# Two-head attention inside a fused embedding, attention and expert block: 64-row matmuls in groups of three steps

### What does this kernel compute?

```python
h = jnp.concatenate([_L0_tok_ref(x, W), _L0_txt_ref(x_txt, ...)], axis=1)      # (16, 1101, 128)
h = h + attention(_layernorm(h))
h = h + ffn(_layernorm(h))

def attention(x):                       # 8 heads, K = 64
    q, k, v = (jnp.einsum('bsd,hdk->bhsk', x, w) for w in (wq, wk, wv))
    scores = jnp.einsum('bhsk,bhtk->bhst', q, k) / sqrt(64)
    probs = jax.nn.softmax(scores, axis=-1)
    o = jnp.einsum('bhst,bhtk->bhsk', probs, v)
    return concat_heads(o) @ head_kernel

def ffn(x):                             # 2 groups of 4 experts, 2 chosen in one group
    h_shared = swiglu(flat @ shared_in_w.T)
    out_shared = h_shared @ shared_out_w.T + shared_out_b
    h_expert = swiglu(flat @ expert_in_w.T)
    routed = cnt @ expert_out_bias
    for e in range(8):
        routed = routed + comb[:, e:e + 1] * (h_expert @ expert_out_weight[e].T)
```

### What does the change do?

Three steps become a group. TensorE's order in a group is: the scores of its three steps and the maxima, then the weighted sums of the three steps of the group before, then the units. Scores and maxima are now made from 64-row matmuls, one head in partitions 0 to 63 and the other in 64 to 127, issued in turn: 4 per head and step in place of 2, and the maxima 1 per head as before, with a contraction of 64 rows in place of 128. High and low parts of both heads lie in one buffer each (`q_hi`, `q_lo`, `k_hi`, `k_lo`), so each projected chunk is copied by one instruction of 128 partitions in place of four of 64, and its low part is made by one in place of two. One reduction takes the maxima of both heads where their banks are neighbours. All banks but `o_ps` (7) form one ring that scores, maxima and units take from in their order of issue. The exponentials have 6 buffers. The plan places units by groups, not by steps.

```diff
-LANES = 4
-SB = 3
-NP = 3
+BANKS = 7
+NP = 6
+
+GROUP = 3
+GROUPS = ALL // GROUP
...
+def row_phase(item, g):
+
+    out, n = [], len(item.maxima[g])
+    for i in range(GROUP):
+        if item.attn:
+            out.append(("score", GROUP * g + i))
+        out += item.maxima[g][i * n // GROUP:(i + 1) * n // GROUP]
+    return out
+
+
+class Banks:
...
+                for u in row_phase(item, g) + item.sums[g] + item.units[g]:
+                    key = (item.b, u)
+                    n = 2 if u[0] in ("score", "max") else 1
+                    ks = [(at + i) % BANKS for i in range(n)]
+                    at += n
...
-        def score(seg, b, s):
+        def score(b, s):
             p, c, t = cut(s)
+            r = p % 2
             if s % STEPS == 0:
                 pe.wait_ge(max_loaded, 64 * (PAIRS * b + p + 1))
+            wait_banks(b, ("score", s))
             c0, cw = CHUNKS[c]
             n = rows(t)
+            for m, (keys, asks) in enumerate(((k_hi, q_hi), (k_hi, q_lo), (k_lo, q_hi), (None, q_max))):
+                for i in range(2):
+                    half = slice(64 * i, 64 * i + 64)
+                    k = k_one[half, 0:n] if keys is None else keys[r][half, t * P:t * P + n]
+                    mm = nc.tensor.matmul(work[0:n, banks.of[b, ("score", s)][i], 0:cw], k,
+                                          asks[r][half, c0:c0 + cw], start=(m == 0), stop=(m == 3))
+                    if m == 3:
+                        mm.then_inc(scores_ready, 1)
+
+        def maximum(b, u):
...
             for i in range(2):
-                h = 2 * s + i
-                wait(pe, probs_ready, 2 * ALL * b + h - SB + 1)
-                o = scores[0:n, h % SB, 0:cw]
-                nc.tensor.matmul(o, k_a[p % 2][i][:, t * P:t * P + n], q_a[p % 2][i][:, c0:c0 + cw],
-                                 start=True, stop=False)
-                nc.tensor.matmul(o, k_b[p % 2][i][:, t * P:t * P + n], q_b[p % 2][i][:, c0:c0 + cw],
-                                 start=False, stop=True).then_inc(scores_ready, 1)
-
-        def weigh(seg, it, b, s):
+                half = slice(64 * i, 64 * i + 64)
+                mm = nc.tensor.matmul(work[0:n, banks.of[b, u][i], 0:cw], q_hi[r][half, j * P:j * P + n],
+                                      k_hi[r][half, c0:c0 + cw], start=True, stop=True)
+            mm.then_inc(max_filled, 1)
+
+        def weigh(b, s):
...
-        def step(seg, it, b, s):
-            units = seg.at[s]
-            if seg.attn:
-                score(seg, b, s)
-            if s == 0 and seg.ends:
-                weigh(seg, it, b - 1, ALL - 1)
-            if seg.attn and s > 0:
-
-                early = len(units) // 2 if s % NT else 0
-                for u in units[:early]:
-                    unit(seg, it, b, u)
-                units = units[early:]
-                weigh(seg, it, b, s - 1)
-            for u in units:
-                unit(seg, it, b, u)
+        def group(item, b, g):
+            for u in row_phase(item, g):
+                if u[0] == "score":
+                    score(b, u[1])
+                else:
+                    maximum(b, u)
+            if item.post and g == 0:
+                for s in range(ALL - GROUP, ALL):
+                    weigh(b - 1, s)
+            if item.attn and g > 0:
+                for s in range(GROUP * (g - 1), GROUP * g):
+                    weigh(b, s)
+            for u in item.sums[g] + item.units[g]:
+                unit(b, u)
...
+            if kb == ka + 1:
+                nc.vector.tensor_reduce(part_max[0:n, :, j, c:c + 1], work[0:n, ka:ka + 2, 0:keys], AX.X,
+                                        ALU.max).then_inc(max_taken, 1)
+            else:
+                nc.vector.tensor_reduce(part_max[0:n, 0, j, c:c + 1], work[0:n, ka, 0:keys], AX.X, ALU.max)
+                nc.vector.tensor_reduce(part_max[0:n, 1, j, c:c + 1], work[0:n, kb, 0:keys], AX.X,
+                                        ALU.max).then_inc(max_taken, 1)
```

More of the change, by code:

```diff
@@ L51 @@
 NEST, SEG = 16, 8
-LANES = 4
-SB = 3
-NP = 3
[L56 to L60, removed]
+BANKS = 7
+NP = 6
+GROUP = 3
+GROUPS = ALL // GROUP
+PAIR = STEPS // GROUP
+PROJ = [1, 1, 2, 2, 2, 3, 3, 3, 4]
+STATS, NORMAL, TURN, GATE, WEIGHTS, COUNT = 4, 5, 6, 8, 9, 10
+LOAD_X = 11
+EMBED = 20
+MAXROW = 7
+STORE = 34
 PAUSE = ("pause",)
@@ L95, in maxima, with is_last_x, job, put @@
 def maxima(p):
[L98 to L106, removed]
+    return [("max", p, j, c) for j in range(NT) for c in range(NC)]
+def is_last_x(u):
+    return u[0] == "up" and u[2:] == (1, u[3], 1)
 def load(u):
-    return LOAD["upx" if u[0] == "up" and u[2:] == (1, u[3], 1) else u[0]]
+    return LOAD["upx" if is_last_x(u) else u[0]]
 def plan(attn, post, prep):
[L114 to L122, removed]
+    at = [[] for _ in range(GROUPS)]
+    used = [list(BASE) if attn else [0, 0, 0] for _ in range(GROUPS)]
+    def job(g, name):
+        used[g][1] += JOB[name]
+    def put(g, u):
+        at[g].append(u)
+        used[g] = [a + b for a, b in zip(used[g], load(u))]
         if u[0] == "sum":
             for part in range(DIV):
[L125 to L128, removed]
+                job(g + 1 + part // 2, "invert")
+            job(g + 2, "scale")
     def fill(units, first, last, weights):
@@ L137, in place @@
         def place(level):
-            s, backlog, places = first, 0, []
+            g, backlog, places = first, 0, []
             for u in units:
-                while s <= last and (u == PAUSE or weighted(used[s]) + backlog >= level):
-                    backlog = max(0, backlog + weighted(used[s]) - level)
-                    s += 1
+                while g <= last and (u == PAUSE or weighted(used[g]) + backlog >= level):
+                    backlog = max(0, backlog + weighted(used[g]) - level)
+                    g += 1
                     if u == PAUSE:
                         break
-                if s > last:
+                if g > last:
                     return None
                 if u != PAUSE:
-                    places.append((s, u))
+                    places.append((g, u))
                     backlog += weighted(load(u))
@@ L152, in fill @@
         while place(level) is None:
-            level += 2
-        for s, u in place(level):
-            put(s, u)
+            level += 4
+        for g, u in place(level):
+            put(g, u)
     if attn:
         for q in range(PAIRS * NC - 1):
-            put(NT * (q + 1) + 2, ("sum", q))
+            put(GROUP * (q + 1), ("sum", q))
     if post:
-        put(1, ("sum", PAIRS * NC - 1))
+        put(0, ("sum", PAIRS * NC - 1))
         for j in range(NT):
             put(PROJ[j], ("proj", j))
-        for g in range(3):
-            job(PROJ[3 * g + 2] + 1, "statistics")
-            put(TURN + g, ("turn2", g))
+        for n in range(3):
+            job(PROJ[3 * n + 2], "statistics")
+            put(TURN, ("turn2", n))
         job(STATS, "moments")
         put(GATE, ("gate",))
-        job(GATE + 1, "rank")
+        job(GATE, "rank")
         job(WEIGHTS, "weights")
-        put(WEIGHTS + 2, ("count",))
+        put(COUNT, ("count",))
     if prep:
         put(EMBED, ("turnx",))
[L174 to L180, removed]
+        for n in range(2):
+            put(EMBED + 1, ("embed", n))
+            job(EMBED + 1, "statistics")
+        job(EMBED + 1, "moments")
+        for n in range(3):
+            put(EMBED + 4, ("turn1", n))
     for p in range(PAIRS):
@@ L183, in plan @@
             nxt = (p + 1) % PAIRS
[L184 to L187, removed]
+            for u in projections(nxt):
+                put(PAIR * p, u)
+            fill(maxima(nxt), PAIR * p + 1, PAIR * p + MAXROW, EVEN_MAX)
+            put(PAIR * p + MAXROW, ("maxrow", nxt))
     if attn:
-        fill([("v", 1, j) for j in range(NT)], MAXROW, 2 * STEPS - 3, EVEN_V)
+        fill([("v", 1, j) for j in range(NT)], PAIR - 1, 2 * PAIR - 2, EVEN_V)
     if prep:
-        fill([("v", 0, j) for j in range(NT)], EMBED + 15, ALL - 2, EVEN_V)
+        fill([("v", 0, j) for j in range(NT)], EMBED + 5, GROUPS - 2, EVEN_V)
     if post:
@@ L198, in plan, with __init__ @@
                 units += [("shared", t), ("expert", t, 0), ("expert", t, 1)]
-        fill(units, WEIGHTS + 3, STORE - 2, EVEN_POST)
+        fill(units, COUNT, STORE - 1, EVEN_POST)
     return at
[L203 to L215, removed]
-            for u in units:
[L217 to L229, removed]
+class Item:
+    def __init__(self, b):
+        self.b = b
+        self.attn, self.post, self.prep = 0 <= b < B, b >= 1, b < B - 1
+        at = PLANS[self.attn, self.post, self.prep]
+        self.maxima = [[u for u in us if u[0] == "max"] for us in at]
+        self.sums = [[u for u in us if u[0] == "sum"] for us in at]
+        self.units = [[u for u in us if u[0] not in ("max", "sum")] for us in at]
@@ new lines, with __init__ @@
```

(195 more changed lines are left out.)

236 lines of the change are left out of this document (91 added, 145 removed).

### What did one profiled run look like?

One profiled execution on the slowest core, in us unless ns is written; L12 is line 12 of the kernel. 1 busy time (PEld: TensorE's weight loads), 2 busy tenths in 40 slices (PEclk: granted clock), 3 DMA queues, 4 the chain that ended last, 5 costly groups with the idle time before them and its releaser, 6 DMA issues. The chain is left out here.

```text
span 5123.3 us, 75838 instructions
## 1 busy us (share of the span) xinstructions
PE 4931.4 (96%) x25829; PEld 3212.1 (63%) x25829; DVE 3809.5 (74%) x8495; ACT 2666.4 (52%) x6408; POOL 2800.9 (55%) x1611
## 2 busy tenths in 40 slices
PE   5999999999999999999999999999999999999997
PEld 3556666666666666666666666666666666666666
DVE  5667778777776777778777777777867777777765
ACT  2565555545545545555555455455455554554542
POOL 0665555555555555555555555555555555555552
PEclk7999999999999999999999999999999999999999
DMA  1000000000000000000000000000000000000000
GB/s 40 6 10 6 6 15 6 10 6 6 15 6 10 6 10 11 6 10 11 10 6 6 10 11 10 6 6 16 6 10 6 6 15 6 10 6 10 6 1 14
DMA packets 42886, 47.97 MB, mean 9 GB/s; under 512 B 26256, under 2 KB 34311, under 8 KB 42503
## 3 DMA queue, kind: packets, MB, share of 16 engines
q1 hardware_dynamic: 42503, 43.12, 2.7%
HBM read 23.45 MB, written 19.09 MB: 8 GB/s over the span
## 5 line engine op out<-in xcount | busy, mean ns | idle before, releaser
L1155 POOL TENSOR_TENSOR sums<-sums,probs 128x736 f32<-128x736 f32 (+3 forms) x1344 | 2389.6, 1778 | 1262.9 <-ACT probs L867 1236.5
L867 ACT ACTIVATE probs<-scores 128x368 f32<-128x368 f32 (+3 forms) x3456 | 1458.8, 474 | 1898.4 <-PE scores L761 1782.0
L925 DVE TENSOR_REDUCE part_max<-work 128x1 f32<-128x368 f32 (+3 forms) x3456 | 1655.7, 527 | 307.0 <-PE work L675 287.0
L778 PE MATMUL o_ps<-probs,values 128*64 128x368 f32 (+1 forms) x6912 | 1446.0, 497 | 0.0
L759 PE MATMUL scores<-q_a,k_a 128*128 128x368 f32 (+3 forms) x3456 | 1164.0, 337 | 5.8 <-DMA q_b<-max_rows 4.0
L761 PE MATMUL scores<-q_b,k_b 128*128 128x368 f32 (+3 forms) x3456 | 1139.6, 330 | 0.0
L675 PE MATMUL work<-k_a,q_a 128*128 128x368 f32 (+3 forms) x3456 | 1088.4, 378 | 50.2 <-DVE part_max L925 24.6
L675 PEld LDWEIGHTS work<-k_a,q_a 128*128 128x128 f32 (+1 forms) x3456 | 578.6, 185 | 778.0 <-issue 624.1
L1151 POOL TENSOR_TENSOR sums<-probs 128x736 f32<-128x736 f32 (+1 forms) x192 | 343.6, 1789 | 786.4 <-ACT probs L867 786.4
L759 PEld LDWEIGHTS scores<-q_a,k_a 128*128 128x128 f32 (+1 forms) x3456 | 636.1, 184 | 61.8 <-ACT probs L867 27.4
L761 PEld LDWEIGHTS scores<-q_b,k_b 128*128 128x128 f32 (+1 forms) x3456 | 636.4, 184 | 19.4
(11 more groups left out here) (186 smaller groups left out, 5000.3 us busy)
## 6 DMA issues: line engine op xcount, KB each, us to landing
resid_rows<-h_in SPq DMA_DIRECT2D x16, 576.0 KB, 2.8
h_out<-resid_rows SPq DMA_DIRECT2D x16, 576.0 KB, 3.8
h_in<-in_pe_table_dram SPq DMA_DIRECT2D x16, 512.0 KB
out_dram<-h_out SPq DMA_DIRECT2D x16, 512.0 KB
q_b<-max_rows SPq DMA_DIRECT2D x128, 4.0 KB
q_b<-max_rows SPq DMA_DIRECT2D x128, 0.3 KB
counts<-in_x_dram SPq DMA_DIRECT2D x16, 116.0 KB, 2.8
out_raw<-n_expert_out_weight_dram SPq DMA_DIRECT2D x1, 1024.0 KB
```

The source lines that it names most:

```text
L778: mm = nc.tensor.matmul(o_ps[64 * i:64 * i + 64, 0:cw], values[0:n, t, h * DH:(h + 1) * DH], probs[0:n, s % NP, i, 0:cw], start=(t == 0), ...
L867: nc.scalar.activation(probs[0:n, s % NP, i, 0:cw], scores[0:n, h % SB, 0:cw], ACT.Exp, scale=DH ** -0.5).then_inc(probs_ready, 1)
L925: nc.vector.tensor_reduce(part_max[0:n, i * NT + j, c:c + 1], w[0:n, 0:keys], AX.X, ALU.max).then_inc(drained[k], 1)
L1155: nc.gpsimd.tensor_tensor(acc, acc, probs[0:n, s % NP, :, 0:cw], ALU.add).then_inc(sums_done, 1)
```

### How long did it take before?

| what | before |
|---|---|
| median of 3 runs | 5127.1 us |
| profiled execution: its own time / its span | 5125.08 us / 5123.3 us |
| granted TensorE clock, mean | 0.988 |
| steps with attention, all items | 16 x 108 = 1728 |
| score matmuls (L759, L761), each | 3456 |
| maximum matmuls (L675), reductions (L925), each | 3456 |

### What did the forecast say?

The prediction took TensorE to bound the kernel nearly everywhere (busy 4931 of 5123 us) and summed 5127 - 290 (maxima) - 230 (mode changes) + 110 (waits) = about 4720 us, with a range of 4480 to 4960 us.

### Faster or slower?

Change in run time: -2.3%.

The changed kernel takes 5005.2 us in the median (4997.7 to 5011.2 us in four runs) against 5125.6 us before: 0.977 of it, with a 95% interval of 0.975 to 0.978. The profiled execution took 5007.3 us, its span is 5005.5 us. It is 120 us faster, where about 400 us were forecast.

A forecast was written before the change was run, and what follows sets the result against it.

The forecast's parts named there:

- That the row halves run side by side: In the scores, 8 half-height matmuls replace 4 full ones; if both row halves run side by side, they cost the same.
- The rival forecast of 6180 us: Row halves do not overlap: scores cost 1175 us more, maxima save nothing; chance 0.08 for slower by over 2%.
- Maxima 290 us cheaper: In the maxima, 3456 matmuls become 1728 side-by-side pairs, each saving 0.17 us, about 290 us.
- Fewer changes of mode, 230 us: Per three steps, three mode changes replace six and weighted sums run back to back, saving about 230 us over 576 groups.
- Waits 110 us: In the row phase, TensorE waits for exponentials and reductions with seven banks in one ring: 0.2 us a group, about 110 us.

### Why was the prediction wrong?

**The main cause of the small gain.** Scores, maxima and units share one ring of seven banks, and the grouped order issues scores and up to six pairs of maxima in one burst. TensorE needs 0.17 us for a pair of maxima, VectorE 0.92 us to reduce it, and in some groups VectorE also comes late from the units before. So TensorE stands still in the row phase, as I call a group's scores and maxima. With reductions that read 32 columns and nothing else changed, the kernel took 4653 us in place of 5005: the waits that short reductions remove, and what hangs on them, cost 352 us, three times the 120 us that the change gained. With one bank less it took 5098 us, so the number of banks does limit it. Of the 352 us, 158 hang on gathering three steps: with each step's weighted sum put back behind its own scores and maxima, short reductions gained only 195 us (5005 to 4811). The 195 us come with what both orders share, and no run divides them further.

**That the row halves run side by side: right.** The two 64-row matmuls of a pair start within 0.03 us of each other, and pairs start 0.17 us apart, as full-height matmuls did, so scores cost nearly the same for twice the instructions. The rival forecast of 6180 us, in which they do not overlap, has no support. The Trainium skill, TensorEngine Tiling (Array Packing), Key Properties, says that different tiles can load weights and multiply in parallel; the trace agrees, with two rows in one start distance.

**Maxima 290 us cheaper: right for the matmuls, eaten by the wait.** The forecast halved the count of maxima in time. Over the whole trace the distances from a maximum to the next start added up to 873 us before and to 873 us after. With short reductions they were 585 us, 288 less. That this is so near to the forecast is in part luck: the sum also holds the waits and changes of mode behind a maximum, and with the weighted sums apart and short reductions it was 436 us.

**Fewer changes of mode, 230 us: right in kind, somewhat too large.** With short reductions scores and weighted sums together held 2493 us (1323 and 1170) against 2668 before (1276 and 1392), 175 us less; some waits remain in this, so it is no clean price of the switches. Put apart again, the weighted sums made the kernel 158 us slower with short reductions, 4811 against 4653 us. With full reductions it was not slower at all, 5005.4 against 5005.2 us: TensorE's waits for reductions were shorter in the spread order (74 us in place of 251), which offset what it lost at the switches. That VectorE and ScalarE empty banks during each weighted sum is how I explain it. The same page of the Trainium skill says that a change of tiling mode drains TensorE. In the trace before, the last matmul ahead of a weighted sum held 0.25 us where the one ahead of it held 0.17, which fits such a drain.

**Waits 110 us: this is the step that failed.** I put the new waits at 0.2 us a group, without setting VectorE's 0.9 us for two heads against the 0.17 us in which TensorE makes them, three to six times in most row phases. I took the fall of VectorE's total busy time as relief; it fell by 436 us (3809.5 to 3373.4), and that did not help where the work is bunched. With the two gains as forecast, the sum without waits is 5127 - 290 - 230 = 4607 us, and the measured 5005 us leave about 400 us for them, where the forecast had 110. With short reductions the kernel took 4653 us, near the forecast's 4720: nearly all of the miss goes with the waits. TensorEngine Tiling (Array Packing) of the Trainium skill, PSUM Bottleneck, names the danger for a larger speed-up: "After 4× TensorE speedup, PSUM copy may become bottleneck". Here it held TensorE back where two row halves ran side by side, with 352 us gained once the reductions were short.

**What the waits also cost: the clock.** The granted clock was 0.988 in the mean before and is 0.973 now. There are two levels, 1.2 and 2.4 GHz, so that is (1 - 0.973) x 2 x 5005 = 270 us at the lower one, against 123 us before, and 149 us with short reductions (0.984 of 4654 us). Of the 352 us, by this estimate, about (270 - 149) / 2 = 60 us come from work done at half speed. Apart from the first and last 110 us, the trace has 47 stretches at the lower clock. In 31 of them the longest wait of TensorE just ahead is one within a row phase, of up to 2.7 us, and in 10 it is one of about 2.1 us among the units, for the counts of the experts. The changed kernel, TensorE's timeline at one wait in a row phase, and its windows (the window; its length, busy time of PE, granted clock, share and GB/s of the DMAs):

```profile
2057.05 0.43 PE L778 MATMUL work<-k_hi,q_hi 64*128 64x366 f32 x2
2060.09 0.43 PE L759 MATMUL work<-q_hi,k_hi 64*128 64x368 f32 x2 [2.61 <-DVE part_max L923]
...
2061.70 3.28 PE L795 MATMUL o_ps<-probs,values 128*64 128x368 f32 x12
```

```profile
2057.30:2060.70 3.40, 0.79 (x9) 1.00 0.38 152
2060.80:2064.20 3.40, 3.40 (x17) 0.50 0.00 0
2064.20:2067.60 3.40, 3.40 (x22) 1.00 0.00 0
```

After a wait of 2.61 us the clock was 0.50, and twelve weighted-sum matmuls held 3.2 us (2061.70 to the next row at 2064.91) in place of 1.9 to 2.0. This wait is lateness and no burst: VectorE was at that time at the statistics of the next item's embedding, which stand ahead of the reductions in its order:

```profile
2055.49 0.69 DVE L997 TENSOR_TENSOR h_in<-work,h_in 128x512 f32<-128x512 f32 x1 [0.17 <-PE work L743]
2056.09 1.96 DVE L1028 BATCH_NORM_STATS2 stats<-h_in 128x6 f32<-128x128 f32 x9
...
2059.03 1.74 DVE L923 TENSOR_REDUCE part_max<-work 128x2 f32<-128x736 f32 x2
```

**What stays open.** How the 352 us divide between VectorE coming late and the burst itself. With three quarters of the experts' sums taken from VectorE (272 us of its busy time) the kernel gained 86 us, so lateness has a part; shorter reductions cure both at once, and take 1125 us of work from VectorE. Per us of work taken away both gained the same 0.3 us. VectorE's load as a whole is not enough as a cause: in the kernel before it was busy 436 us longer, and TensorE's idle time for reductions was 25 us in place of 251.

```profile
PE work L675 <- DVE part_max L925: 24.6, 29, 1.4
```

With the weighted sums apart a us less of VectorE's work gained only 0.17 us (195 of 1147). So the order and the ring set what VectorE's work costs. The kernel before was not run with short reductions, nor the new order with separate banks for scores and units, so what the shared ring costs by itself is not shown. Nor did any run separate the waits that don't show as idle time. That placing the maxima among the units would be better was tried: 5145.6 us, slower than before the change.

### What carries over to other kernels?

Work that is gathered to save changes of mode on TensorE is also gathered for whoever empties the banks. Set the rate of the emptying engine against TensorE's within the burst, not only over the kernel: here 0.92 us of VectorE for 0.17 us of TensorE, and seven banks between. If the burst outruns the ring, what the order saves comes back as a wait, and the busy shares of a whole kernel (VectorE 67%) don't show it; a run with that one operation shortened shows what the wait is worth, and the same shortening in the other order shows how much of it the gathering caused (here 158 of 352 us).

### What did the runs show of the hardware?

- Two 64-row matmuls of 368 columns on the two row halves start within 0.03 us of each other and together cost 0.17 us, as one full-height matmul does.
- Three weighted sums on column halves in a run hold 1.9 to 2.0 us, one alone 0.77: in a run each costs some 0.1 us less.
- Reducing two banks of 368 columns takes VectorE 917 ns, two of 32 columns 224 ns: (917 - 224) / (736 - 64) = 1.03 ns a column.
- One wait of 2.61 us within busy work was followed by a stretch at 0.50 of the clock; the changed kernel spent about 270 us at that level, more than twice the time of before.
